# The last part of a Mamba2 and mixture-of-experts layer: who makes the scale, who adds the residual when, and which queue loads and stores

## Chip, cores and metric

The kernel runs on one core of a Trainium2 chip. The metric is the device time of one execution in microseconds; the median of three runs of the kernel before is 1321.91 us (1321.75 to 1323.96).

## What is computed

Two layers one after the other on x of 2 x 4096 tokens with 256 features, each between two layer norms with a residual: a Mamba2 block, then a mixture of 64 experts (8 chosen for each token, 128 places for each expert) beside a shared expert. The change touches only the last lines of the second layer: the sum of the routed and the shared part, its layer norm, and the addition to x.

```python
def _layernorm(x, axis=-1, eps=1e-05):
    m = jnp.mean(x, axis=axis, keepdims=True)
    v = jnp.var(x, axis=axis, keepdims=True)
    return (x - m) / jnp.sqrt(v + eps)
...
gu = x @ shared_gate_up_w
shared = _silu(gu[:, :Is]) * gu[:, Is:] @ shared_down_w
shared = shared * jax.nn.sigmoid(x @ shared_gate_w)
...
y = out_e[e_flat, slot] * w_flat[:, None]
y = jnp.where((pos < CAPACITY)[:, None], y, jnp.zeros_like(y))
y = y.reshape(T, TOP_K, H).sum(axis=1)
return (y + shared).reshape(B, S, H)
...
x = x + _layernorm(_L0_attn_ref(_layernorm(x, axis=-1), ...), axis=-1)
x = x + _layernorm(_L0_ffn_ref(_layernorm(x, axis=-1), ...), axis=-1)
```

## The kernel before

The tokens are worked in 32 steps of 128 tokens of both batches. The kernel has three stages, each a block in which the five engines run instruction lists of their own, and in which only semaphores order one engine against another: a preparation; the Mamba2 layer; and the experts. x stays in SBUF throughout (`x_all`).

The stage of the experts has two parts. In the first, the 64 experts run in 16 rounds of four, and the shared expert's work for steps 0 to 23 runs between them. GpSimd scatters the experts' rows into a table in HBM (`routed_d`) with adding transfers. The shared part of steps 0 to 15 is kept in SBUF (`shared`), that of steps 16 to 23 in HBM (`shared_d`).

The **last part**, which the change is about, starts when the scatters are done. It has two things to do. First, the shared expert for steps 24 to 31, called tiles t = 0 to 7. A tile's normalized and transposed x (`xt`, from `xnt_d`) is loaded by SP into one of two buffers. ACT copies its high part (`xt_hi`) and DVE makes the low part (`xt_lo`, L1920): `split_tile`, ahead of the tile's own lap by one. PE makes four up-projections (parts 0 to 3, into banks 1 to 4), ACT the silu of each, DVE the product with the gate (L1948, L1950, L1975, L1996), ACT the high part of the product (`act_hi`), DVE the low part (`act_lo`, the last L2018), and PE the down-projection, one tile later.

Second, sum, norm and residual of all 32 steps, four in each of eight laps n: steps 2n, 2n+1, n+16 and n+24, to which the code gives the numbers k = 1, 3, 2 and 0. Tile n+24 is that of k = 0, so the shared expert runs LEAD = 3 laps ahead: lap n works on tile t = n+3, laps -3 to -1 on tiles alone, and laps 5 to 7 have none left. In a lap, a step goes this way: SP loads its routed sums (`load_sums`, into `routed[:, k]`; for k = 2 the shared part as well, `load_later`); the sum is made (k = 0 and 2 by DVE at L1934 and L1981; k = 1 and 3 by GpSimd's `stored_sums`, two laps ahead, for laps 0 to 4, and by DVE at L1941 and L1966 for laps 5 to 7); DVE takes mean and variance (`bn_stats`, `bn_aggr`, the last of a lap at L2014); GpSimd adds epsilon and takes the power -1/2 (scale, `frs`), first for k = 0 (L2110, L2112), then for the other three at once (L2115, L2117); DVE makes the shift, -mean x scale, in the next lap (L1958, L1960); ACT normalizes in place, two instructions for each step (L1742, L1747, L1757, L1763); GpSimd adds the result to x (L2120, L2123, L2126, L2129); SP stores (`store`).

What sets the order is the list of each engine, written out by hand. On GpSimd a lap is: scale of lap n, the four residuals of lap n, sums for lap n+2. On SP it is: loads for lap n+1 as soon as the sums of lap n have emptied the buffers, tile n+5 between them, and the stores of lap n-1 between those. ACT and DVE begin a lap with `split_tile(n+4)`, which waits for that tile's load. The sums are kept in a buffer of two laps (`f_sum`).

Of the kernel before, what the change touches and what calls it, by code (L numbers as in the profile page):

```python
# [66 lines left out]
def build(nc, x_d, w_in_d, conv_w_d, conv_b_d, dt_bias_d, a_log_d, d_d, norm_w_d, w_out_d,  # L67
# [8 lines left out]
    with ctx:  # L76
# [1179 lines left out]
        f_sum = view(2, 4, NB, DM)  # L1256
# [7 lines left out]
        act_hi, act_lo = ([sb(f"act_{part}{v}", [P, FS // P, NB * P], F32R) for v in range(2)] for part in ("hi", "lo"))  # L1264
        row_of = sb("row_of", [P, NE], U32)
# [40 lines left out]
        f_mean0, f_mean123 = sem("f_mean0"), sem("f_mean123")  # L1306
        f_var0, f_var123 = sem("f_var0"), sem("f_var123")
        f_scale0, f_scale123 = sem("f_scale0"), sem("f_scale123")
        f_shift0, f_shift123 = sem("f_shift0"), sem("f_shift123")
# [41 lines left out]
        with nc.Block() as block:  # L1351
            @block.sync
            def _(eng):
# [77 lines left out]
                for n in range(9):  # L1431
                    if n < 7:
                        eng.wait_ge(f_added1, n + 1)
                        load_sums(1, 2 * n + 2, routed_loaded1)
                        eng.wait_ge(f_added3, n + 1)
                        load_sums(3, 2 * n + 3, routed_loaded3)
                        if n + LEAD + 2 < 8:
                            eng.wait_ge(m_xt_split, n + LEAD + 9)
                            load_tile(n + LEAD + 2)
                        eng.wait_ge(f_added0, n + 1)  # L1440
                        load_sums(0, n + 25, routed_loaded0)
                    if n > 0:
                        eng.wait_ge(f_ready1, n)
                        store(2 * n - 2, out_stored1)
                        eng.wait_ge(f_ready3, n)
                        store(2 * n - 1, out_stored3)
                        eng.wait_ge(f_ready2, n)
                        store(n + 15, out_stored2)
                    if n < 7:
                        eng.wait_ge(f_added2, n + 1)  # L1450
                        load_later(n + 1)
                        load_sums(2, n + 17, routed_loaded2)
                    if n > 0:
                        eng.wait_ge(f_ready0, n)
                        store(n + 23, out_stored0)
# [153 lines left out]
            def _(eng):  # L1609
# [109 lines left out]

                split_tile(0)  # L1720
                for n in range(-LEAD, 9):
# [3 lines left out]
                    if t < 8:  # L1725
# [11 lines left out]
                        copy(act_hi[t % 2][:, 1], bank[2][:, NB * P:2 * NB * P]).then_inc(m_act_high1, 1)  # L1737
                    if 0 < n:
                        v = (n - 1) % 2
                        eng.wait_ge(f_shift123, n)  # L1740
                        for b in range(NB):
                            last = nc.scalar.activation(f_sum[:, v, 1, b, :], f_sum[:, v, 1, b, :], ACT.Identity, bias=fshift[:, v, 1, b:b + 1], scale=frs[:, v, 1, b:b + 1])  # L1742
                        last.then_inc(f_normed1, 1)
                    if 0 < n:
                        v = (n - 1) % 2
                        for b in range(NB):
                            last = nc.scalar.activation(f_sum[:, v, 3, b, :], f_sum[:, v, 3, b, :], ACT.Identity, bias=fshift[:, v, 3, b:b + 1], scale=frs[:, v, 3, b:b + 1])  # L1747
                        last.then_inc(f_normed3, 1)
# [5 lines left out]
                    if 0 < n:  # L1754
                        v = (n - 1) % 2
                        for b in range(NB):
                            last = nc.scalar.activation(f_sum[:, v, 2, b, :], f_sum[:, v, 2, b, :], ACT.Identity, bias=fshift[:, v, 2, b:b + 1], scale=frs[:, v, 2, b:b + 1])  # L1757
                        last.then_inc(f_normed2, 1)
                    if 0 < n:
                        v = (n - 1) % 2  # L1760
                        eng.wait_ge(f_shift0, n)
                        for b in range(NB):
                            last = nc.scalar.activation(f_sum[:, v, 0, b, :], f_sum[:, v, 0, b, :], ACT.Identity, bias=fshift[:, v, 0, b:b + 1], scale=frs[:, v, 0, b:b + 1])  # L1763
                        last.then_inc(f_normed0, 1)
                    if t < 8:
# [4 lines left out]
            def _(eng):  # L1770
# [152 lines left out]
                for n in range(-LEAD, 9):  # L1923
                    t, v, u = n + LEAD, n % 2, (n - 1) % 2
                    if t + 1 < 8:
                        split_tile(t + 1)
                    if 0 <= n < 8:
# [3 lines left out]
                        if n > 1:  # L1931
                            eng.wait_ge(f_ready0, n - 1)
                        for b in range(NB):
                            last = nc.vector.scalar_tensor_tensor(f_sum[:, v, 0, b, :], bank[OUT[n % 4]][:, b * DM:(b + 1) * DM], shared_tanh[:, b, 24 + n:25 + n],  # L1934
                                                                  routed[:, 0, b, :], ALU.mult, ALU.add)
                        last.then_inc(f_added0, 1)
                        if n >= 8 - LEAD:
                            eng.wait_ge(routed_loaded1, 16 * n + 16)
                            if n > 1:
                                eng.wait_ge(f_ready1, n - 1)  # L1940
                            nc.vector.tensor_tensor(f_sum[:, v, 1], routed[:, 1], shared[:, :, 2 * n, :], ALU.add).then_inc(f_added1, 1)  # L1941
                        eng.wait_ge(f_added1, n + 1)
                        for b in range(NB):
                            last = nc.vector.bn_stats(fst[:, v, 1, b, :], f_sum[:, v, 1, b, :])
# [6 lines left out]
                    if 0 <= n < 8:  # L1951
                        eng.wait_ge(f_added0, n + 1)
                        for b in range(NB):
                            last = nc.vector.bn_stats(fst[:, v, 0, b, :], f_sum[:, v, 0, b, :])
                        last.then_inc(f_stats0, 1)
                    if 0 < n:
                        eng.wait_ge(f_scale123, n)
                        nc.vector.scalar_tensor_tensor(fshift[:, u, 1:4], fmv[:, u, 1:4, :, 0], -1.0, frs[:, u, 1:4], ALU.mult, ALU.mult).then_inc(f_shift123, 1)  # L1958
                        eng.wait_ge(f_scale0, n)
                        nc.vector.scalar_tensor_tensor(fshift[:, u, 0], fmv[:, u, 0, :, 0], -1.0, frs[:, u, 0], ALU.mult, ALU.mult).then_inc(f_shift0, 1)  # L1960
                    if 0 <= n < 8:
                        if n >= 8 - LEAD:
                            eng.wait_ge(routed_loaded3, 16 * n + 16)
                            if n > 1:
                                eng.wait_ge(f_ready3, n - 1)
                            nc.vector.tensor_tensor(f_sum[:, v, 3], routed[:, 3], shared[:, :, 2 * n + 1, :], ALU.add).then_inc(f_added3, 1)  # L1966
                        eng.wait_ge(f_added3, n + 1)
                        for b in range(NB):
                            last = nc.vector.bn_stats(fst[:, v, 3, b, :], f_sum[:, v, 3, b, :])
# [6 lines left out]
                    if 0 <= n < 8:  # L1976
                        eng.wait_ge(routed_loaded2, 16 * n + 16)
                        eng.wait_ge(later_loaded, 16 * n + 16)
                        if n > 1:
                            eng.wait_ge(f_ready2, n - 1)  # L1980
                        nc.vector.tensor_tensor(f_sum[:, v, 2], routed[:, 2], later_shared, ALU.add).then_inc(f_added2, 1)  # L1981
# [15 lines left out]
                    if 0 <= n < 8:  # L1997
                        eng.wait_ge(f_added2, n + 1)
                        for b in range(NB):
                            last = nc.vector.bn_stats(fst[:, v, 2, b, :], f_sum[:, v, 2, b, :])  # L2000
# [5 lines left out]
                        last.then_inc(f_mean0, 1)  # L2006
# [3 lines left out]
                    if 0 <= n < 8:  # L2010
# [4 lines left out]
                        last.then_inc(f_mean123, 1)  # L2015
# [5 lines left out]
            def _(eng):  # L2021
# [72 lines left out]
                def stored_sums(n):  # L2094
                    eng.wait_ge(routed_loaded1, 16 * n + 16)
                    if n > 1:
                        eng.wait_ge(f_ready1, n - 1)
                    nc.gpsimd.tensor_tensor(f_sum[:, n % 2, 1], routed[:, 1], shared[:, :, 2 * n, :], ALU.add).then_inc(f_added1, 1)
                    eng.wait_ge(routed_loaded3, 16 * n + 16)
                    if n > 1:  # L2100
                        eng.wait_ge(f_ready3, n - 1)
                    nc.gpsimd.tensor_tensor(f_sum[:, n % 2, 3], routed[:, 3], shared[:, :, 2 * n + 1, :], ALU.add).then_inc(f_added3, 1)
# [3 lines left out]
                for n in range(8):  # L2106
                    v = n % 2
                    eng.wait_ge(f_mean0, n + 1)
                    eng.nop(nofuse=True)
                    nc.gpsimd.tensor_scalar(fve[:, v, 0], fmv[:, v, 0, :, 1], EPS, None, ALU.add).then_inc(f_var0, 1)  # L2110
                    eng.wait_ge(f_var0, n + 1)
                    nc.gpsimd.tensor_tensor(frs[:, v, 0], fve[:, v, 0], minus_half[:, :], ALU.pow).then_inc(f_scale0, 1)  # L2112
                    eng.wait_ge(f_mean123, n + 1)
                    eng.nop(nofuse=True)
                    nc.gpsimd.tensor_scalar(fve[:, v, 1:4], fmv[:, v, 1:4, :, 1], EPS, None, ALU.add).then_inc(f_var123, 1)  # L2115
                    eng.wait_ge(f_var123, n + 1)
                    nc.gpsimd.tensor_tensor(frs[:, v, 1:4], fve[:, v, 1:4], minus_half[:, :].unsqueeze(1).broadcast_to([P, 3, NB]), ALU.pow).then_inc(f_scale123, 1)  # L2117
                    eng.wait_ge(f_normed1, n + 1)
                    x_now = of_step(x_all, 2 * n)
# [42 lines left out]
```

## Time and profile before

| | us |
|---|---|
| median of three runs | 1321.91 |
| the profiled execution, by its own time | 1329.72 |
| its span in the trace | 1327.7 |

| engine | busy us | share of the span |
|---|---|---|
| PE | 1185.0 | 89% |
| DVE | 943.1 | 71% |
| ACT | 913.1 | 69% |
| POOL (GpSimd) | 928.9 | 70% |

The profile is one execution, taken by the hardware profiler. Times in the rows count from the start of the span; a row of a timeline gives start and length in us, the engine, the line of the kernel, the operation and what it writes and reads. "x2" is two instructions merged to one row. In square brackets stands how long the engine was idle before the row and what ended it. SPq is the list of SP, in which the issues of transfers stand; the transfer itself goes on after the issue, until it lands. Everything that lies in this one block of memory is named `experts_arena`: the sums, the scales, the loaded tiles. The last part runs from about 1206 us to the end of the span.

### The profile page before, as it was taken

How to read it: one execution, taken by the hardware profiler on the slowest of the kernel's cores; microseconds unless marked ns; L12 is line 12 of the kernel's file. 1: busy time of each engine (PE TensorE's matmuls, PEld its weight loads, DVE VectorE, ACT ScalarE, POOL GpSimd, SP SyncE). 2: the span in 40 equal slices, each digit the busy share in tenths (PEclk: the TensorE clock that was granted, in tenths of full speed). 3: DMA queues.
4: the chain of work that ended last, by engine and by line, in shares of the span. 5: the costliest groups of instructions: out<-in, count | busy, mean ns of one | idle time of the engine just before them, and what ended most of it. 6: DMA issues, size and time to landing. Idle time of an engine off the chain costs nothing. (4 is left out here: it accounts for less than half of the span.)

```text
span 1327.7 us, 27660 instructions
## 1 busy us (share of the span) xinstructions
PE 1185.0 (89%) x8420; PEld 1061.5 (80%) x8420; DVE 943.1 (71%) x3214; ACT 913.1 (69%) x2013; POOL 928.9 (70%) x1153
## 2 busy tenths in 40 slices
PE   1899999999999999999999998399889989998960
PEld 1778888888888888888888887299888988898960
DVE  3788988989989989989989886444434343443884
ACT  2688998988988988988989886334534343443553
POOL 1578887777777778778778777256666666663586
PEclk9899999999999999999999998599999999999985
DMA  3801011011011010110110100257676767664575
GB/s 123 293 9 33 28 41 44 28 47 36 28 47 36 30 53 28 32 51 28 39 44 28 33 30 23 94 159 179 149 172 158 171 158 176 162 152 109 172 225 166
DMA packets 113927, 119.91 MB, mean 90 GB/s; under 512 B 20880, under 2 KB 100048, under 8 KB 113872
## 3 DMA queue, kind: packets, MB, share of 16 engines
q1 hardware_dynamic: 99536, 96.16, 23.1%
q0 software_dynamic: 14336, 23.08, 9.3%
q8 instruction: 27, 0.44, 0.1%
q14 instruction: 28, 0.23, 0.1%
HBM read 70.63 MB, written 48.56 MB: 90 GB/s over the span
## 5 line engine op out<-in xcount | busy, mean ns | idle before, releaser
L1108 POOL TENSOR_TENSOR mamba_arena<-mamba_arena 128x512 f32<-128x512 f32 (+2 forms) x384 | 379.3, 998 | 149.5 <-DVE mamba_arena L862 118.5
L862 DVE TENSOR_TENSOR mamba_arena<-bank,mamba_arena 128x512 f32<-128x512 f32 (+2 forms) x352 | 168.1, 490 | 36.5 <-POOL mamba_arena L1108 14.3
L502 PE MATMUL bank<-identity,mamba_arena 128*128 128x128 f32 x704 | 110.7, 277 | 28.8 <-ACT mamba_arena L713 27.1
L502 PEld LDWEIGHTS bank<-identity,mamba_arena 128*128 128x128 f32 x704 | 86.4, 146 | 49.5 <-ACT mamba_arena L713 28.7
L1469 PE MATMUL bank<-xt_hi,wsgu_hi 128*128 128x256 f32 x384 | 114.4, 298 | 8.0 <-DVE xt_lo L1845 2.7
L1469 PE MATMUL bank<-xt_lo,wsgu_hi 128*128 128x256 f32 x384 | 109.6, 286 | 0.0
L1469 PE MATMUL bank<-xt_hi,wsgu_lo 128*128 128x256 f32 x384 | 109.6, 286 | 0.0
L709 ACT ACTIVATE mamba_arena<-bank 128x512 f32<-128x512 f32 x192 | 100.2, 539 | 9.8 <-PE bank L502 7.3
L1469 PEld LDWEIGHTS bank<-xt_hi,wsgu_hi 128*128 128x128 f32 x384 | 74.0, 193 | 9.9 <-DVE xt_lo L1845 3.3
L862 DVE TENSOR_TENSOR mamba_arena<-bank_s,mamba_arena 128x1024 f32<-128x1024 f32 x64 | 78.4, 1225 | 4.5 <-ACT bank_s L723 2.8
L713 ACT ACTIVATE mamba_arena<-x_all,mamba_arena 128x256 f32 (+1 forms) x128 | 69.4, 595 | 11.0 <-DVE mamba_arena L862 11.0
L1469 PEld LDWEIGHTS bank<-xt_lo,wsgu_hi 128*128 128x128 f32 x384 | 74.0, 193 | 0.4
L1469 PEld LDWEIGHTS bank<-xt_hi,wsgu_lo 128*128 128x128 f32 x384 | 73.9, 192 | 0.0
L644 PEld LDWEIGHTS bank<-mamba_arena 128*128 128x128 f32 x256 | 47.3, 194 | 33.2 <-ACT mamba_arena L812 19.5
L1108 POOL TENSOR_TENSOR mamba_arena<-mamba_arena,minus_half 128x2 f32<-128x2 f32 x96 | 68.2, 711 | 7.8
L1108 POOL TENSOR_TENSOR run_moving<-run_t,head_of 64x512 fp32r<-64x512 f32 x64 | 66.3, 1036 | 10.1 <-ACT run_t L817 7.6
L644 PE MATMUL bank<-mamba_arena 128*128 128x256 f32 x256 | 65.0, 398 | 1.4
L524 PEld LDWEIGHTS bank<-mamba_arena 128*128 128x128 f32 x256 | 48.5, 190 | 20.3 <-issue 14.9
L613 PE MATMUL bank<-mamba_arena 128*128 128x64 f32 x512 | 62.4, 276 | 1.5 <-DVE chosen L862 1.5
L613 PEld LDWEIGHTS bank<-mamba_arena 128*128 128x128 f32 x512 | 61.3, 196 | 1.9 <-issue 1.9
L546 PE MATMUL bank<-mamba_arena 128*128 128x64 f32 x512 | 60.8, 272 | 0.0
L524 PE MATMUL bank<-mamba_arena 128*128 128x256 f32 x256 | 60.6, 379 | 0.2 <-ACT mamba_arena L709 0.2
(384 smaller groups left out, 4356.5 us busy)
## 6 DMA issues: line engine op xcount, KB each, us to landing
experts_arena<-in_egu SPq DMA_DIRECT2D x64, 256.0 KB, 3.7
routed_sum<-zeros SPq DMA_DIRECT2D x1, 8320.0 KB, 29.3
x_all<-in_x SPq DMA_DIRECT2D x32, 256.0 KB, 2.8
token_table<-mamba_arena SPq DMA_DIRECT2D x64, 128.0 KB, 1.7
normed_transposed<-mamba_arena SPq DMA_DIRECT2D x32, 256.0 KB, 2.0
experts_arena<-normed_transposed SPq DMA_DIRECT2D x32, 256.0 KB, 3.6
experts_arena<-in_edown SPq DMA_DIRECT2D x64, 128.0 KB, 3.1
experts_arena<-routed_sum SPq DMA_DIRECT2D x32, 256.0 KB, 3.8
```

The lines of the kernel that those rows point to most:

```text
L502: return nc.tensor.transpose(out, in_, identity[:, :])
L524: last = nc.tensor.matmul(bank[0][:, 1 * DM:2 * DM], yt[:, 1, c, :], w_out[:, c, :], start=c == 0, stop=c == KI - 1)
L546: last = nc.tensor.matmul(bank[5][:, h * HD:(h + 1) * HD], decay[:, 0, h, :], xdt[:, 0, h, :], start=True, stop=True)
L613: last = nc.tensor.matmul(bank[2][:, h * HD:(h + 1) * HD], decay[:, 1, h, :], xdt[:, 1, h, :], start=True, stop=True)
L644: last = nc.tensor.matmul(bank[0][:, 0 * DM:1 * DM], yt[:, 0, c, :], w_out[:, c, :], start=c == 0, stop=c == KI - 1)
L709: return nc.scalar.activation(out, in_, ACT.Copy)
L713: last = nc.scalar.activation(out[:, b, :], x[b], ACT.Identity, bias=shift[:, b:b + 1], scale=scale[:, b:b + 1])
L862: return nc.vector.tensor_tensor(out, a, b, op)
L1108: return nc.gpsimd.tensor_tensor(out, a, b, op)
L1469: last = nc.tensor.matmul(out[:, f * 256:(f + 1) * 256], w[:, k, columns], x[:, k, :], start=n == 0, stop=n == len(parts) - 1)
```

## The change

- GpSimd makes the scale of all four steps of a lap with one power over eight columns, and the shift too: a multiplication of the mean by -1 beside the addition of epsilon, and a product behind the power. DVE's two shift instructions go.
- GpSimd adds the residuals of lap n-1 behind scale and shift of lap n, and then makes the sums for lap n+2 as before. There is a ninth turn for the last residuals.
- The sums have a buffer of three laps. The third lies in `act_s`, which the last part doesn't use.
- The loads of sums leave SP's list but for those of lap 0. ACT issues them: those of k = 1, 3 and 0 ahead of its first normalization, `load_later` and that of k = 2 behind its last.
- SP's list for the last part is now, for each lap: the load of tile n+5 (laps 0 to 2), then the four stores, each behind the wait for its residual.

```diff
-        f_sum = view(2, 4, NB, DM)
+        f_sums = [view(4, NB, DM) for _ in range(2)]
...
+        f_sums.append(act_s[:, :, :, :].rearrange("p v c t -> p (v c t)").rearrange("p (s b d) -> p s b d", s=4, b=NB))
...
# SP
-                for n in range(9):
-                    if n < 7:
-                        eng.wait_ge(f_added1, n + 1)
-                        load_sums(1, 2 * n + 2, routed_loaded1)
-                        eng.wait_ge(f_added3, n + 1)
-                        load_sums(3, 2 * n + 3, routed_loaded3)
-                        if n + LEAD + 2 < 8:
-                            eng.wait_ge(m_xt_split, n + LEAD + 9)
-                            load_tile(n + LEAD + 2)
-                        eng.wait_ge(f_added0, n + 1)
-                        load_sums(0, n + 25, routed_loaded0)
-                    if n > 0:
-                        eng.wait_ge(f_ready1, n)
-                        store(2 * n - 2, out_stored1)
...
+                for n in range(8):
+                    if n + LEAD + 2 < 8:
+                        eng.wait_ge(m_xt_split, n + LEAD + 9)
+                        load_tile(n + LEAD + 2)
+                    eng.wait_ge(f_ready1, n + 1)
+                    store(2 * n, out_stored1)
+                    eng.wait_ge(f_ready3, n + 1)
+                    store(2 * n + 1, out_stored3)
+                    eng.wait_ge(f_ready2, n + 1)
+                    store(n + 16, out_stored2)
+                    eng.wait_ge(f_ready0, n + 1)
+                    store(n + 24, out_stored0)
...
# ACT
+                    if 0 <= n < 7:
+                        eng.wait_ge(f_added1, n + 1)
+                        load_sums(1, 2 * n + 2, routed_loaded1)
+                        eng.wait_ge(f_added3, n + 1)
+                        load_sums(3, 2 * n + 3, routed_loaded3)
+                        eng.wait_ge(f_added0, n + 1)
+                        load_sums(0, n + 25, routed_loaded0)
                     if 0 < n:
                         v = (n - 1) % 2
-                        eng.wait_ge(f_shift123, n)
+                        f_now = f_sums[(n - 1) % 3]
+                        eng.wait_ge(f_shift, n)
...
+                    if 0 <= n < 7:
+                        eng.wait_ge(f_added2, n + 1)
+                        load_later(n + 1)
+                        load_sums(2, n + 17, routed_loaded2)
...
# DVE
-                for n in range(-LEAD, 9):
-                    t, v, u = n + LEAD, n % 2, (n - 1) % 2
+                for n in range(-LEAD, 8):
+                    t, v, f_now = n + LEAD, n % 2, f_sums[n % 3]
...
-                        if n > 1:
-                            eng.wait_ge(f_ready0, n - 1)
...
+                        if n > 2:
+                            eng.wait_ge(f_ready0, n - 2)
...
-                    if 0 < n:
-                        eng.wait_ge(f_scale123, n)
-                        nc.vector.scalar_tensor_tensor(fshift[:, u, 1:4], fmv[:, u, 1:4, :, 0], -1.0, frs[:, u, 1:4], ALU.mult, ALU.mult).then_inc(f_shift123, 1)
-                        eng.wait_ge(f_scale0, n)
-                        nc.vector.scalar_tensor_tensor(fshift[:, u, 0], fmv[:, u, 0, :, 0], -1.0, frs[:, u, 0], ALU.mult, ALU.mult).then_inc(f_shift0, 1)
...
# GpSimd
+                def scale_and_shift(n):
+                    v = n % 2
+                    eng.wait_ge(f_mean, n + 1)
+                    eng.nop(nofuse=True)
+                    nc.gpsimd.tensor_scalar(fve[:, v], fmv[:, v, :, :, 1], EPS, None, ALU.add).then_inc(f_var, 1)
+                    nc.gpsimd.tensor_scalar(fshift[:, v], fmv[:, v, :, :, 0], -1.0, None, ALU.mult).then_inc(f_var, 1)
+                    eng.wait_ge(f_var, 2 * n + 2)
+                    nc.gpsimd.tensor_tensor(frs[:, v], fve[:, v], minus_half[:, :].unsqueeze(1).broadcast_to([P, 4, NB]), ALU.pow).then_inc(f_scale, 1)
+                    eng.wait_ge(f_scale, n + 1)
+                    nc.gpsimd.tensor_tensor(fshift[:, v], fshift[:, v], frs[:, v], ALU.mult).then_inc(f_shift, 1)
+
+                def add_residual(n):
+                    f_now = f_sums[n % 3]
+                    for k, step, normed, ready in ((1, 2 * n, f_normed1, f_ready1), (3, 2 * n + 1, f_normed3, f_ready3),
+                                                   (2, n + 16, f_normed2, f_ready2), (0, n + 24, f_normed0, f_ready0)):
+                        eng.wait_ge(normed, n + 1)
+                        x_now = of_step(x_all, step)
+                        nc.gpsimd.tensor_tensor(x_now, x_now, f_now[:, k], ALU.add).then_inc(ready, 1)
...
+                for n in range(9):
+                    if n < 8:
+                        scale_and_shift(n)
+                    if n > 0:
+                        add_residual(n - 1)
                     if n + 2 < 8 - LEAD:
                         stored_sums(n + 2)
```

## Rows read from the trace of the kernel before

**Rows 1.** Windows of two laps: us, length, busy (instructions) by engine, clock, transfers.
```profile
core 0: us, PE busy (x) PEld busy (x) DVE busy (x) ACT busy (x) POOL busy (x), PEclk, DMA share, GB/s
...
1252.00:1263.40 11.40, 10.57 (x87) 10.20 (x87) 9.47 (x31) 7.11 (x19) 9.83 (x11) 1.00 0.74 232
...
1285.60:1294.90 9.30, 5.04 (x24) 4.74 (x23) 7.13 (x23) 4.04 (x8) 7.73 (x10) 0.68 0.82 256
```

**Rows 2.** Waits of the last part from 1223 us: total, times, longest.
```profile
ACT experts_arena L1742 <- DVE experts_arena L1958: 24.9, 7, 5.2
POOL x_all L2120 <- ACT experts_arena L1742: 13.4, 8, 3.6
```

**Rows 3.** Timeline of DVE: start, length, line, operation, count.
```profile
1241.72 0.68 DVE L1920 TENSOR_TENSOR xt_lo<-experts_arena,xt_hi 128x512 fp32r<-128x512 f32 x1
...
1243.76 0.41 DVE L1948 TENSOR_TENSOR bank<-bank,silu_s 128x256 f32<-128x256 f32 x1
...
1248.76 0.43 DVE L1996 TENSOR_TENSOR bank<-bank,silu_s 128x256 f32<-128x256 f32 x1 [0.18 <-ACT silu_s L1751]
...
1250.22 0.24 DVE L2014 BATCH_NORM_AGGREGATE experts_arena<-experts_arena 128x2 f32<-128x6 f32 x2
...
1251.79 0.95 DVE L1920 TENSOR_TENSOR xt_lo<-experts_arena,xt_hi 128x512 fp32r<-128x512 f32 x1
...
1263.05 1.00 DVE L1920 TENSOR_TENSOR xt_lo<-experts_arena,xt_hi 128x512 fp32r<-128x512 f32 x1
...
1295.02 0.88 DVE L1934 SCALAR_TENSOR_TENSOR experts_arena<-bank_s,shared_tanh,experts_arena 128x256 f32<-128x256 f32 x2 [1.91 <-POOL x_all L2129]
...
1298.22 0.68 DVE L1966 TENSOR_TENSOR experts_arena<-experts_arena 128x512 f32<-128x512 f32 x1
...
1308.85 1.47 DVE L1981 TENSOR_TENSOR experts_arena<-experts_arena 128x512 f32<-128x512 f32 x1
...
1311.34 0.25 DVE L2014 BATCH_NORM_AGGREGATE experts_arena<-experts_arena 128x2 f32<-128x6 f32 x2
```

**Rows 4.** Timeline of POOL, same columns.
```profile
1193.68 0.95 POOL L2090 DMA_INDIRECT experts_arena<-token_table,gather_now  x1 [0.30 <-issue]
...
1266.01 0.22 POOL L2110 TENSOR_SCALAR experts_arena<-experts_arena 128x2 f32<-128x2 f32 x1
1266.32 0.71 POOL L2112 TENSOR_TENSOR experts_arena<-experts_arena,minus_half 128x2 f32<-128x2 f32 x1
...
1267.35 1.35 POOL L2117 TENSOR_TENSOR experts_arena<-experts_arena,minus_half 128x6 f32<-128x6 f32 x1
...
1274.76 1.08 POOL L2098 TENSOR_TENSOR experts_arena<-experts_arena 128x512 f32<-128x512 f32 x1
...
1317.41 1.09 POOL L2120 TENSOR_TENSOR x_all<-x_all,experts_arena 128x512 f32<-128x512 f32 x1 [1.40 <-ACT experts_arena L1742]
...
1320.55 1.09 POOL L2129 TENSOR_TENSOR x_all<-x_all,experts_arena 128x512 f32<-128x512 f32 x1
```

**Rows 5.** Timeline of SP's list: issues of transfers; x3 is three in a row.
```profile
1223.14 1.40 SPq L1411 DMA_DIRECT2D experts_arena<-routed_sum  x3
...
1241.22 0.47 SPq L1408 DMA_DIRECT2D experts_arena<-normed_transposed  x1
...
1255.18 0.52 SPq L1408 DMA_DIRECT2D experts_arena<-normed_transposed  x1
```

**Rows 6.** From issue to landing in the last part: tiles (first), loads of sums (second).
```profile
DMA to landing us min/median/max: 2.6/3.6/5.6
...
DMA to landing us min/median/max: 2.8/3.7/5.4
```

**Rows 7.** Timeline of ACT in lap 1: first normalization, silu 3, copy of part 3, tile.
```profile
1246.39 1.09 ACT L1742 ACTIVATE experts_arena<-experts_arena 128x256 f32<-128x256 f32 x2
...
1248.36 0.37 ACT L1751 ACTIVATE silu_s<-bank 128x256 f32<-128x256 f32 x1
...
1250.86 0.38 ACT L1611 ACTIVATE act_hi<-bank 128x256 fp32r<-128x256 f32 x1
1251.12 0.64 ACT L1611 ACTIVATE xt_hi<-experts_arena 128x512 fp32r<-128x512 f32 x1
```

More of the change, by code:

```diff
@@ L1746, in _ @@
                         for b in range(NB):
-                            last = nc.scalar.activation(f_sum[:, v, 3, b, :], f_sum[:, v, 3, b, :], ACT.Identity, bias=fshift[:, v, 3, b:b + 1], scale=frs[:, v, 3, b:b + 1])
+                            last = nc.scalar.activation(f_now[:, 3, b, :], f_now[:, 3, b, :], ACT.Identity, bias=fshift[:, v, 3, b:b + 1], scale=frs[:, v, 3, b:b + 1])
                         last.then_inc(f_normed3, 1)
@@ L1756, in _ @@
                         for b in range(NB):
-                            last = nc.scalar.activation(f_sum[:, v, 2, b, :], f_sum[:, v, 2, b, :], ACT.Identity, bias=fshift[:, v, 2, b:b + 1], scale=frs[:, v, 2, b:b + 1])
+                            last = nc.scalar.activation(f_now[:, 2, b, :], f_now[:, 2, b, :], ACT.Identity, bias=fshift[:, v, 2, b:b + 1], scale=frs[:, v, 2, b:b + 1])
                         last.then_inc(f_normed2, 1)
@@ L1760, in _ @@
                         v = (n - 1) % 2
-                        eng.wait_ge(f_shift0, n)
                         for b in range(NB):
-                            last = nc.scalar.activation(f_sum[:, v, 0, b, :], f_sum[:, v, 0, b, :], ACT.Identity, bias=fshift[:, v, 0, b:b + 1], scale=frs[:, v, 0, b:b + 1])
+                            last = nc.scalar.activation(f_now[:, 0, b, :], f_now[:, 0, b, :], ACT.Identity, bias=fshift[:, v, 0, b:b + 1], scale=frs[:, v, 0, b:b + 1])
                         last.then_inc(f_normed0, 1)
+                    if 0 <= n < 7:
+                        eng.wait_ge(f_added2, n + 1)
+                        load_later(n + 1)
+                        load_sums(2, n + 17, routed_loaded2)
                     if t < 8:
@@ L2005, in _ @@
                             last = nc.vector.bn_aggr(fmv[:, v, 0, b, :], fst[:, v, 0, b, :])
-                        last.then_inc(f_mean0, 1)
+                        last
                     if t < 8:
@@ L2014, in _ @@
                             last = nc.vector.bn_aggr(fmv[:, v, 2, b, :], fst[:, v, 2, b, :])
-                        last.then_inc(f_mean123, 1)
+                        last.then_inc(f_mean, 1)
                     if t < 8:
```

87 lines of the change are left out of this document (28 added, 59 removed).

## The prediction

> **What bounds the kernel now.** I read the table of windows first, one window for each lap of the last part's loop. In the lap from 1252.0 to 1263.4 us PE, DVE and POOL are all busy for most of 11.4 us, POOL for 9.83; in the lap from 1285.6 to 1294.9 PE has its last tile behind it, and POOL is still busy for 7.73 of 9.3 us [rows 1]. The waits name the cycle: ACT stands 24.9 us in seven places before the first normalization of a lap, until DVE has made the shift, and POOL stands 13.4 us in eight before the first residual addition, until ACT has normalized [rows 2]. So a lap is a chain through POOL: scale, shift on DVE, normalization on ACT, four residual additions, sums for a later lap, scale again. DVE's split of the next tile shows its length: 1251.79 and 1263.05, 11.26 us apart; in the laps without a tile the same chain is shorter (1295.02 begins one of them) [rows 3]. The last residual addition ends at 1320.55 + 1.09 = 1321.64 [rows 4]; the span ends 6.1 us later, with the last store.
>
> **What the change takes off that chain.** The shift goes from DVE to POOL, and the residuals of lap n-1 are added behind the scale of lap n, when ACT has long normalized them. So the two waits above go. POOL's work for a lap is then: two small multiplications and additions at 0.31 from start to start, the power for eight columns, 1.35 + (1.35 - 0.71) x 2/4 = 1.67 from the rows for six and two columns, and a small product, 0.3: in all 2.6 us of scale; four residual additions 1317.41 to 1321.64 = 4.23 us; two sums, 2 x 1.08 = 2.2 us as long as POOL makes them [rows 4]. That is 9.0 us, and it is no longer what ends last.
>
> **What it puts in the way: the tile loads.** SP keeps the loads of the tiles for the shared expert, and now issues in each lap: tile n+5, then the four stores of lap n, each behind the wait for its residual. The load of tile 6 (lap 1) therefore stands behind the last store of lap 0, whose residuals POOL adds only behind the scale of lap 1; tile 7 stands likewise behind lap 1. Before, they left at 1241.22 and 1255.18 [rows 5]. ACT's high part of tile 6 is the first instruction of lap 2 on ACT, and everything of that lap on ACT, DVE and PE queues behind it. (Tile 5 leaves in lap 0 ahead of any store and costs nothing.)
>
> Prices: an issue is 1.40/3 = 0.47 us [rows 5]; from issue to landing a tile takes 3.6 us (2.6 to 5.6) and a load of sums 3.7 (2.8 to 5.4) [rows 6].
>
> What an issue costs on ACT no row shows, as ACT issues none before. Five a lap move there. From below it is nothing, if ACT's arithmetic covers it; from above POOL's 0.95 us for an indirect one [rows 4]. I take SP's 0.47, a plain transfer of the same size and nearest in kind. The Trainium skill, DMA: Bandwidth & Descriptors, section Issuing engines are not separate DMA queues, says that starting transfers on several engines saves only the sequencer's time for it, usually little beside the transfer; with the roughly 50 ns for dispatch that its section Anatomy of one DMA gives for GpSimd's path the time would come out some 6 us under my forecast. No run here shows it.
>
> **First wait (tile 6).** ACT reaches the slot of the first normalization of lap 1 at 1246.39 [rows 7]. Now three issues come first (1.41), then steps 1 and 3 are normalized (1248.36 - 1246.39 = 1.97), then silu 3 to DVE's product (0.40) and from there to DVE's last aggregate 1250.22 + 0.24 - 1248.76 = 1.70 [rows 3, 7]: 1251.9. POOL must first make the sums for lap 2, whose second load leaves ACT at 1246.86; the first lands at 1250.1, two sums later it is 1252.3. This is later, so scale 1 runs 1252.3 to 1254.9, the residuals of lap 0 to 1259.1, SP issues one store (0.47 and a hand-over, 0.55) and then the tile, which lands 3.6 later: 1263.3. ACT's high part, 0.64 [rows 7], then lets DVE's split start at 1263.95. It was 1251.79: 12.2 us late.
>
> **Second wait (tile 7).** From split to split: to the end of ACT's copy of part 1, 2.04 (1241.72 to 1243.76, a lap with no collision at its start) + 0.42 for the product, its hand-over 0.09 and three slots of ACT at 0.27, 3.36; issues 1.41, normalizations 1.97, 0.40, 1.70: the last aggregate is at 8.84 [rows 3, 7]. The sums for lap 3: 3.36 + 3.7 + 2.2 = 9.26, later again. Scale 2.6, residuals 4.23, store 0.55, landing 3.6, high part 0.64: 20.9 us for the lap, 9.6 more than 11.26. Tile 7's split begins at 1284.85, 21.8 late. In each wait DVE and ACT stand still for about 9.8 us, as their own work in lap 1 ends at 1246.39 + 1.41 + 1.97 + 2.50 + 0.94 + 0.93 = 1254.1 (the last three are explained under lap 3) and in lap 2 11.1 us after the split. PE may come back from its idle time at a lower clock, as in the window with 0.68 [rows 1], but the longest work that a lap waits for from it, the up-projection of part 3, has over 3 us of slack behind it in my order of events, so it costs nothing.
>
> **The laps without a wait.** Lap 3 is ACT's: 3.36 + 1.41 + 1.97, then silu 3 to the copy of part 3 is 2.50 (1248.36 to 1250.86), two issues 0.94, the copy and DVE's difference to the next lap 0.93 (1250.86 to 1251.79): 11.1 us [rows 3, 7]; lap 4 starts at 1295.95. It has no tile to split, 0.68 less: 10.4, lap 5 starts at 1306.4. In laps 5 to 7 DVE makes the sums itself: from its first addition to the end of the sum of step 3 it takes 1298.22 + 0.68 - 1295.02 = 3.9; the two short shifts that go from it I set against collisions with POOL. Only then may ACT issue two loads, the second 0.47 later, and it lands 3.7 after that: 8.1 us, and the next lap begins with that very load. Two such laps bring lap 7 to 1322.6. There the sum of step 2 waits for its load, which ACT issues behind two issues and four normalizations: 3.9 + 0.94 + 3.94 + 0.47 + 3.7 = 12.95 after lap 6 began, 4.85 into lap 7. From that sum to the last aggregate took 1311.34 + 0.25 - 1308.85 = 2.74, with a collision with POOL in it; I take 2.4: 1329.9. The engines' transfers bound these laps too: nine of 262 kB each, 2.36 MB, at 256 GB/s for a share of 0.82, thus 312 GB/s when all are busy, 7.6 us [rows 1], a little less than the lap.
>
> **The end.** Behind the last aggregate POOL now has scale 2.6, the residuals of lap 6, 4.23, and those of lap 7, 4.23, as they stand in one order: 11.06 us, beside which ACT's last normalizations (3.94) are hidden. 1329.9 + 11.1 = 1341.0, against 1321.64: 19.3 us late. The profiled execution took 1329.72 us (span 1327.7 and 2.0 around it), so the sum for it is 1349.0; the median of the runs shown is 7.8 us under that execution, and I put the same 19.3 us on it: 1321.91 + 19.3 = 1341.2, in round numbers 1341.
>
> **Ends of the range.** With issues on ACT free, the first two waits shrink by 0.5 each (the sums' second load leaves that much sooner), laps 3 and 4 by 2.35 each, the rest by about 1.5: -7. With 0.95 each: +1, +1, +2.4, +2.4, +2.5: +9.5. Both tiles landing in 2.6 give -2, in 5.6 +4. So 1331 to 1353.
>
> **Rivals.**
> The tile is there in time (the other side): if tiles 6 and 7 had landed before ACT asks, laps 1 to 4 would be ACT's 12.3 (to 1254.1), 11.1, 11.1 and 10.4, laps 5 and 6 8.1, lap 7 7.25 and the end 11.06: last residual at 1321.2, 0.4 us sooner, time 1321.5; with free issues POOL's 9.0 us would bound the laps and it would be about 1314. It decides if the residuals of lap 0 end before about 1250, so that the tile lands by 1254. For it: SP has nothing else to issue for most of a lap; against it: the residuals are ordered behind scale 1, which needs DVE's end of lap 1, 1250.46 even before. Chance 0.05.
> Issues on ACT are dear, 0.95 us as POOL's: 1350. For it: nothing on ACT shows a price; against it: SP's rows. Chance 0.10.
> The transfers bound laps 5 to 7: the share of 0.82 is for it, and if these laps stay at the 9.3 of before the time is 1341 + 3 x 1.2 = 1345. Against it, 312 GB/s leave room for a lap of 7.6. Chance 0.09.
>
> **How the numbers follow.** My forecast, two waits for a tile, has 0.76, alone 1333 to 1349; the two dear cases lie inside 1331 to 1353. 0.2% is 2.6 us, what a measurement can tell from no change. All cases but the first rival are slower by far more: 0.95. The first rival splits between no change (0.02, issue at 0.47) and faster (0.03).
>
> **What would show it.** In the changed profile the loads of tiles 6 and 7 stand on SP directly behind the store of step n+24 of the lap before, near 1260 and 1281; DVE's split stands idle about 10 us twice, released through ACT's high part by a transfer of the tile; POOL no longer waits before the first residual addition; and behind DVE's last aggregate come eight residual additions. It is wrong if the tile loads leave before 1250, if these two idle times are missing or short, or if laps 3 and 4 last much longer than 11 us, which would put the price on ACT's issues.

## The result and the profile after

The changed kernel takes 1339.55 us (median of four runs, 1334.23 to 1342.3) against 1321.83 us for the kernel before, beside it: 1.0119 times as long, 95% interval 1.0093 to 1.0145. It is slower, by 17.7 us; 1341.0 was forecast. Timed again with the first experiments it took 1334.54 us (six runs, 1332.88 to 1340.08) against 1322.3: 1.0096, interval 1.0075 to 1.0118.

The two profiled executions of it, 1338.52 and 1333.94 us, show where they differ: lap 1 begins at 1236.29 us in the one and at 1232.36 in the other, and from there to the end of the last residual they take 94.38 and 93.73. So the stretch ahead of lap 1 makes most of that difference. The change touches only lap 0 of it, and lap 0 takes 9.70 us in both kernels. The last part is therefore better compared by its own length, counted from DVE's split at the start of lap 1 to the end of the last residual addition. These are four executions, one row each: before, before in another execution, after, after in another.

```profile
1241.72:1321.64 79.92, 40.50 (x311) 39.25 (x309) 57.10 (x191) 42.84 (x98) 65.13 (x69) 0.79 0.65 207
```
```profile
1234.93:1314.85 79.92, 39.53 (x311) 38.36 (x309) 57.12 (x191) 42.84 (x98) 65.13 (x69) 0.79 0.64 206
```
```profile
1236.29:1330.67 94.38, 42.30 (x311) 41.54 (x309) 53.49 (x175) 43.20 (x98) 65.12 (x71) 0.74 0.55 179
```
```profile
1232.36:1326.09 93.73, 42.36 (x311) 41.60 (x309) 53.37 (x175) 43.11 (x98) 64.52 (x71) 0.74 0.55 178
```

The columns are those of [rows 1]. The change costs 14.46 and 13.81 us here, where the forecast's sum said 19.3. The engines have nearly the same work as before: DVE is busy 3.6 us less (16 instructions fewer), PE 1.8 us more with as many instructions, at a lower mean clock (0.74 from 0.79). What grew is time in which they wait. (The execution from which all the forecast's rows were read took 7.8 us more than its median; both executions of the kernel before have 79.92 in this part, so that excess lay ahead of it.)

**Lap by lap.** The same table for the kernel after, laps 1 to 7 and the end:

```profile
1236.29:1257.14 20.85, 16.90 (x143) 16.70 (x141) 8.78 (x29) 7.34 (x18) 12.07 (x15) 1.00 0.46 152
1257.14:1276.54 19.40, 10.16 (x72) 9.99 (x72) 8.07 (x29) 6.96 (x18) 8.70 (x10) 0.78 0.42 136
1276.54:1286.05 9.51, 4.94 (x26) 4.97 (x27) 7.98 (x28) 6.56 (x17) 2.97 (x5) 0.54 0.44 139
1286.05:1295.06 9.01, 5.67 (x48) 5.47 (x47) 7.38 (x29) 6.17 (x15) 7.87 (x9) 1.00 0.64 213
1295.06:1303.85 8.79, 4.62 (x24) 4.42 (x24) 6.96 (x22) 3.54 (x8) 8.06 (x9) 0.72 0.78 256
1303.85:1312.05 8.20, 0.00 (x0) 0.00 (x0) 6.89 (x21) 3.51 (x9) 7.47 (x9) 0.50 0.84 268
1312.05:1319.54 7.49, 0.00 (x0) 0.00 (x0) 7.42 (x21) 5.07 (x11) 7.26 (x6) 0.50 0.60 203
1319.54:1330.67 11.13, 0.00 (x0) 0.00 (x0) 0.00 (x0) 4.05 (x8) 10.73 (x12) 0.50 0.50 168
```

Laps 1 and 2 took 10.07 and 11.26 us before [rows 3] and take 20.85 and 19.40 now, of which DVE is busy for 8.78 and 8.07. The waits of the last part, which answer to [rows 2], say for what (engine, tile and line <- who ended the wait: us in all, times, longest):

```profile
DVE xt_lo L1922 <- ACT xt_hi L1596: 19.4, 2, 9.8
...
ACT xt_hi L1596 <- DMA experts_arena<-normed_transposed: 19.0, 2, 9.6
...
ACT experts_arena L1741 <- POOL experts_arena L2113: 5.2, 2, 4.7
POOL experts_arena L2108 <- DVE experts_arena L2013: 4.9, 7, 1.0
```

Of the two waits of before, POOL's 13.4 us for the first normalization are gone. ACT's 24.9 us for the shift are down to 5.2, and 4.7 of these lie behind the last lap (L2113 is the shift, now on POOL). In laps 5 and 6 ACT now stands 5.6 and 4.7 us ahead of its issues instead, until DVE has made the sum of step 3. DVE and ACT wait twice for the load of a tile instead. SP's queue and POOL's timeline show why the load is late (start and length in us; they answer to [rows 5] and [rows 4]):

```profile
1250.10 3.52 SPq L1412 DMA_DIRECT2D out<-x_all  x4
1253.67 0.47 SPq L1406 DMA_DIRECT2D experts_arena<-normed_transposed  x1
1269.36 3.52 SPq L1412 DMA_DIRECT2D out<-x_all  x4
1272.92 0.47 SPq L1406 DMA_DIRECT2D experts_arena<-normed_transposed  x1
```
```profile
1246.42 0.26 POOL L2108 TENSOR_SCALAR experts_arena<-experts_arena 128x8 f32<-128x8 f32 x1 [1.05 <-DVE experts_arena L2013]
1246.75 0.24 POOL L2109 TENSOR_SCALAR experts_arena<-experts_arena 128x8 f32<-128x8 f32 x1
1247.07 1.67 POOL L2111 TENSOR_TENSOR experts_arena<-experts_arena,minus_half 128x8 f32<-128x8 f32 x1
1248.82 0.21 POOL L2113 TENSOR_TENSOR experts_arena<-experts_arena 128x8 f32<-128x8 f32 x1
1248.98 4.23 POOL L2121 TENSOR_TENSOR x_all<-x_all,experts_arena 128x512 f32<-128x512 f32 x4
```

Each row of four issues on SP is four stores, one behind each residual of the lap before, and right behind the fourth stands the tile. The residuals of lap 0 end at 1253.21; the issue of tile 6 starts at 1253.67, ACT's high part at 1256.48, DVE's split at 1257.14. Tile 7 follows the same way.

### The profile page after: what moved, and what is told of

Read it like the earlier page. It is cut to its first block and busy times, and to the rows that moved or that the text cites. A ratio compares the mean times of both kernels' runs of the same rounds, so it can differ in the third digit from the quotient of the medians.

```text
span 1336.8 us, 27633 instructions
## 1 busy us (share of the span) xinstructions
PE 1187.5 (89%) x8420; PEld 1064.1 (80%) x8420; DVE 939.0 (70%) x3198; ACT 914.3 (68%) x2013; POOL 928.5 (69%) x1153
## 5 line engine op out<-in xcount | busy, mean ns | idle before, releaser
L1454 PEld LDWEIGHTS bank<-xt_hi,wsgu_hi 128*128 128x128 f32 x384 | 75.1, 196 | 24.9 <-issue 18.1
```

The lines of the kernel that those rows point to most:

```text
L1454: last = nc.tensor.matmul(out[:, f * 256:(f + 1) * 256], w[:, k, columns], x[:, k, :], start=n == 0, stop=n == len(parts) - 1)
```

## The experiments

**The tiles ahead of the stores.** The change as it is, but SP issues the loads of tiles 5, 6 and 7 before it waits for any residual.

```diff
+                for n in range(3):
+                    eng.wait_ge(m_xt_split, n + LEAD + 9)
+                    load_tile(n + LEAD + 2)
                 for n in range(8):
-                    if n + LEAD + 2 < 8:
-                        eng.wait_ge(m_xt_split, n + LEAD + 9)
-                        load_tile(n + LEAD + 2)
                     eng.wait_ge(f_ready1, n + 1)
```

> The changed kernel with one edit: SP issues tiles 5, 6 and 7 ahead of all stores of the last part, each as soon as its buffer is free. Theory (two waits for a tile): both idle stretches of ACT before the high part of a tile, 9.45 and 9.59 us, go, and DVE's splits of tiles 6 and 7 come some 9.7 us sooner each; laps 1 to 4 then last 9 to 11 us each. Time 1339.6 - 19.4 = 1320, within 3 us of it, about the time of the kernel before. Rival (the tile is not the cause, but ACT's issues or POOL's later residuals are, and the tile's wait only covers them): the idle time comes back in front of another instruction of lap 2 or 3, and the time stays above 1333.

Measured: 1318.18 us (eight runs), 0.9961 of the kernel before, interval 0.9946 to 0.9976. Both waits for a tile are gone, and with them 16.4 us of the second timing of the change. What is left of the change is faster than before: the last part takes 75.15 us, from 79.92. Laps 2 to 6 give back 7.0 us (9.80, 9.60, 8.92, 8.27 and 8.83, where before took 11.26, 11.88, 10.84, 9.25 and 9.24); lap 1, which now holds the issues of ACT, costs 1.2, and lap 7 with the eight residuals behind it 1.1.

**One tile only.** Tiles 5 and 6 go early, tile 7 stays behind the stores of lap 1 (the loop above runs to 2, and `if n == 2` keeps the load in the loop of stores).

> The changed kernel with tile 6 issued ahead of all stores and tile 7 left where the change put it, behind the stores of lap 1. Theory: one wait of some 9.6 us is left, in front of the high part of tile 7, and the time lies half way, 1339.6 - 9.7 = 1330 (1327 to 1333). Rival (the first wait moves what the second would have cost, so that one wait less brings little or all): near 1339 or near 1320.

Measured: 1327.36 us (ten runs), 1.0029, interval 1.0014 to 1.0044. One wait, its row first below, with 9.7 us.

**The same order of SP in the kernel before.** Nothing else of the change: only the loads of tiles 6 and 7 move behind the stores of SP's laps 1 and 2.

```diff
-                        if n + LEAD + 2 < 8:
+                        if n == 0:
                             eng.wait_ge(m_xt_split, n + LEAD + 9)
                             load_tile(n + LEAD + 2)
...
                     if n > 0:
                         eng.wait_ge(f_ready0, n)
                         store(n + 23, out_stored0)
+                    if 0 < n and n + LEAD + 2 < 8:
+                        eng.wait_ge(m_xt_split, n + LEAD + 9)
+                        load_tile(n + LEAD + 2)
```

> The kernel before with one edit: the loads of tiles 6 and 7 go to the end of SP's laps 1 and 2, behind the four stores there (residuals of laps 0 and 1). Theory: this part of the change alone makes it slower, but by less than in the changed kernel, as its residuals are not a lap late: the last residual of lap 0 ends at 1252.2, tile 6 leaves about 1253.1 and lands 3 to 3.6 us later, 5 us after ACT asks for it; POOL's chain has some slack there, so each of the two tiles costs about 4 us, time 1322 + 8 = 1330 (1326 to 1333). Rival (a late tile is hidden by POOL's chain): no change from before, 1322.

Measured: 1328.81 us (six runs), 1.005, interval 1.0033 to 1.0066. Rows of the waits, of the kernel with one late tile and then of this one:

```profile
DVE xt_lo L1925 <- ACT xt_hi L1599: 9.7, 1, 9.7
```
```profile
DVE xt_lo L1923 <- ACT xt_hi L1614: 12.8, 2, 6.5
ACT xt_hi L1614 <- DMA experts_arena<-normed_transposed: 12.4, 2, 6.3
```

So the place of the tile loads behind the stores is enough by itself to make a kernel slower. The last part takes 87.89 us, 8.0 more than before, which is about 4 for each tile, as expected. It costs less than in the kernel after, as here the residuals of a lap are added in that lap: tile 6 leaves at 1244.30, 11.4 us after the split that begins lap 1 (1232.89), in the kernel after 17.4 (1253.67 - 1236.29).

**The change unaltered, again**, beside these three on one chip.

> The changed kernel unaltered, for a narrower interval and a second trace. Theory: the two waits of some 9.6 us stand in this trace as well, within 1 us; time 1337 to 1342, and from run to run it moves with the part ahead of the last part, not with the laps. Rival (the waits hang on when transfers land in one execution): the waits differ by several us.

Measured: 1334.54 us, below the 1337 to 1342 that were expected, with the same two waits (9.61 and 9.79 us). By lengths of the last part the series is 75.15 us (tiles early), 84.26 (one late), 93.73 (both late): each wait is worth 9.1 to 9.5 us.

**Residuals in their own lap.** What makes the first experiment faster than before? I held that it was the scale of four steps with its shift on POOL, and that the later residuals mattered little. Here, with the tiles early, only the order of POOL goes back.

```diff
-                for n in range(9):
-                    if n < 8:
-                        scale_and_shift(n)
-                    if n > 0:
-                        add_residual(n - 1)
+                for n in range(8):
+                    scale_and_shift(n)
+                    add_residual(n)
                     if n + 2 < 8 - LEAD:
                         stored_sums(n + 2)
```

> The changed kernel with the tiles issued first (as in the first experiment, 1318.2) and POOL's residual additions back in their own lap, right behind its scale. Theory (with the tiles in time ACT's list sets laps 1 to 4, and POOL's order is worth little): normalizations 2 and 3 come about 1 and 2.4 us later than there, as POOL's lap grows to scale 2.6 + 1.25 for ACT + 4.5 + sums 2.2, and the end gets 3.1 us shorter, as no residuals of lap 6 stand before those of lap 7: 1317 (1315 to 1320). Rival (the residuals one lap later are what made that kernel faster than before): back at 1322 or above.

Measured: 1323.95 us (twelve runs) against 1323.89, ratio 1.0007, interval 0.9992 to 1.0022; the last part takes 81.95 us, from 75.15 with the tiles early. My theory fell: without the later residuals nothing is gained, and the last part is 2.0 us longer than that of the kernel before (79.92). POOL's timeline of one lap shows the old chain back; the waits below it are ACT's and POOL's in the whole last part, for those laps whose sums lie in `experts_arena`:

```profile
1247.35 0.26 POOL L2108 TENSOR_SCALAR experts_arena<-experts_arena 128x8 f32<-128x8 f32 x1
...
1249.75 0.54 POOL L2113 TENSOR_TENSOR experts_arena<-experts_arena 128x8 f32<-128x8 f32 x1
1251.50 2.13 POOL L2121 TENSOR_TENSOR x_all<-x_all,experts_arena 128x512 f32<-128x512 f32 x2 [1.21 <-ACT experts_arena L1741]
1254.00 2.14 POOL L2121 TENSOR_TENSOR x_all<-x_all,experts_arena 128x512 f32<-128x512 f32 x2 [0.37 <-ACT experts_arena L1756]
1256.09 1.54 POOL L2098 TENSOR_TENSOR experts_arena<-experts_arena 128x512 f32<-128x512 f32 x1
1257.59 1.09 POOL L2102 TENSOR_TENSOR experts_arena<-experts_arena 128x512 f32<-128x512 f32 x1
1258.77 0.25 POOL L2108 TENSOR_SCALAR experts_arena<-experts_arena 128x8 f32<-128x8 f32 x1
```
```profile
ACT experts_arena L1741 <- POOL experts_arena L2113: 18.4, 5, 5.5
...
POOL x_all L2121 <- ACT experts_arena L1741: 10.3, 6, 3.4
```

With the laps whose sums lie in the third buffer, `act_s`, these waits are 25.4 us in seven places and 12.7 in eight, near the 24.9 and 13.4 of before. From scale to scale it is 1258.77 - 1247.35 = 11.42 us, and POOL never waits for anything but ACT in it: a chain, as before. In the first experiment the same rows are, with the residuals of the lap before:

```profile
1252.96 0.25 POOL L2108 TENSOR_SCALAR experts_arena<-experts_arena 128x8 f32<-128x8 f32 x1 [0.37 <-DVE experts_arena L2013]
...
1255.52 4.23 POOL L2121 TENSOR_TENSOR x_all<-x_all,experts_arena 128x512 f32<-128x512 f32 x4
1260.24 1.09 POOL L2098 TENSOR_TENSOR experts_arena<-experts_arena 128x512 f32<-128x512 f32 x1 [0.49 <-DMA experts_arena<-routed_sum]
1261.29 1.09 POOL L2102 TENSOR_TENSOR experts_arena<-experts_arena 128x512 f32<-128x512 f32 x1
1262.74 0.25 POOL L2108 TENSOR_SCALAR experts_arena<-experts_arena 128x8 f32<-128x8 f32 x1 [0.37 <-DVE experts_arena L2013]
```

9.78 us, and POOL waits for DVE's last aggregate: the scale no longer ends the lap. The wait for ACT went with the order, not with the merged scale.

**The residuals of lap 6 on DVE.** Behind DVE's last aggregate POOL has eight additions. Here DVE, which has nothing left then, makes four of them (tiles early; a semaphore of its own tells SP).

```diff
+                for k, step, normed in ((1, 12, f_normed1), (3, 13, f_normed3), (2, 22, f_normed2), (0, 30, f_normed0)):
+                    eng.wait_ge(normed, 7)
+                    x_now = of_step(x_all, step)
+                    nc.vector.tensor_tensor(x_now, x_now, f_sums[0][:, k], ALU.add).then_inc(d_ready, 1)
...
-                    if n > 0:
+                    if n > 0 and n != 7:
                         add_residual(n - 1)
```

> The changed kernel with the tiles issued first, and DVE, which is idle by then, adds the residuals of lap 6 instead of POOL. Theory: behind the last aggregate POOL has scale 2.6 and then follows ACT's four normalizations, the last addition ends 1.1 us behind the last of them: the end shrinks from 11.1 to 7.9 us, time 1318.2 - 3.2 = 1315 (1313 to 1317). Rival (DVE's additions and POOL's collide and POOL loses what it was spared): 1318.

Measured: 1314.98 us (six runs), beside 1323.89 for the kernel before: 0.9939, interval 0.9923 to 0.9956, so faster than both kernels. DVE's four additions, and POOL beside and behind them:

```profile
1301.80 2.47 DVE L2021 TENSOR_TENSOR x_all<-x_all,experts_arena 128x512 f32<-128x512 f32 x4
```
```profile
1302.04 0.52 POOL L2112 TENSOR_SCALAR experts_arena<-experts_arena 128x8 f32<-128x8 f32 x1 [0.32 <-DVE experts_arena L2013]
...
1306.67 4.23 POOL L2125 TENSOR_TENSOR x_all<-x_all,experts_arena 128x512 f32<-128x512 f32 x4 [1.20 <-ACT experts_arena L1741]
```

The end, behind DVE's last aggregate, is 1310.90 - 1301.88 = 9.0 us, from 11.1; 7.9 was expected. Of the 4.23 taken from POOL, 1.2 come back as a wait for ACT's first normalization, which the eight additions had covered, and 0.8 as a slower scale (1302.04 to 1305.46 instead of 2.6), while DVE's additions run beside it.

**More issues on ACT.** The tiles early, and in laps 0 to 6 ACT issues five more small loads (1 KB each, into a buffer that nothing reads): three behind the three ahead of the first normalization, two at the lap's end.

```diff
                         load_sums(0, n + 25, routed_loaded0)
+                        more_issues(5 * n, 5 * n + 3)
...
                         load_sums(2, n + 17, routed_loaded2)
+                        more_issues(5 * n + 3, 5 * n + 5)
```

> The changed kernel with the tiles issued first, and on ACT five more issues in each of laps 0 to 6, of small loads that nothing uses (two columns of a tile into a scratch): three behind the three ahead of the first normalization, two behind the two at the end of a lap. It measures what an issue costs on ACT. What the trace of the changed kernel says: ACT stands 0.8 to 0.9 us for the first three together, as ACT's queue takes issues while ACT still computes, and nothing for the other two. So the three more cost their full length, about 1.3 us in each of laps 1 to 4, the two more nothing: +5 us, 1323 (1321 to 1326). As I priced it in the prediction, 0.47 for each of five: +9.4 or more, 1328. If all hide: 1318.

Measured: 1324.15 us (twelve runs) beside 1323.89 for the kernel before: 1.001, interval 0.9995 to 1.0026. The last part takes 80.12 us, 5.0 more than with the tiles early and nothing added; lap 0, ahead of it, takes 11.19 us instead of 9.70. Lap 1 takes as long as without them (11.31 and 11.29), laps 2 to 4 1.6 to 2.0 more each. ACT's timeline, first of the kernel after (three issues, then two), then of this one (six, then four; the first normalization is L1749 here). ACTq is ACT's list, in which the issues stand:

```profile
1259.98 0.37 ACTq L1706 DMA_DIRECT2D experts_arena<-routed_sum  x1
1259.98 0.38 ACT L1726 ACTIVATE silu_s<-bank 128x256 f32<-128x256 f32 x1
1260.25 0.39 ACT L1596 ACTIVATE act_hi<-bank 128x256 fp32r<-128x256 f32 x1
1260.39 1.00 ACTq L1706 DMA_DIRECT2D experts_arena<-routed_sum  x2
1261.44 1.09 ACT L1741 ACTIVATE experts_arena<-experts_arena 128x256 f32<-128x256 f32 x2 [0.80 <-issue]
1262.44 0.59 ACT L1746 ACTIVATE experts_arena<-experts_arena 128x256 f32<-128x256 f32 x1
1262.53 0.35 ACTq L1709 DMA_DIRECT2D experts_arena<-shared_rows  x1
```
```profile
1253.72 1.09 ACTq L1709 DMA_DIRECT2D experts_arena<-routed_sum  x2
1254.84 1.60 ACTq L1716 DMA_DIRECT2D extra<-normed_transposed  x3
1256.49 0.60 ACT L1749 ACTIVATE experts_arena<-experts_arena 128x256 f32<-128x256 f32 x1 [2.54 <-issue]
1256.77 0.33 ACTq L1712 DMA_DIRECT2D experts_arena<-shared_rows  x1
```

The first issue starts with the silu, the next two beside the copy; ACT stands still for 0.80 us of their 1.4. The two at the lap's end leave while the normalizations still run, and cost nothing, even with two more. In lap 0, which has no normalizations, four there leave ACT idle for 1.31 us. The three added ones ahead of the normalization have no arithmetic left to lie beside: 2.54 us of idle time, 1.7 more, which is the 1.60 of their row.

**The kernel before, once more**, for the length of its last part.

> The kernel before unaltered, for a second trace of it. From DVE's split of lap 1 to the end of the last residual addition it took 79.9 us in the trace that the prediction was read from. Theory: the same length here within 0.5 us, and the 7.8 us by which that profiled execution was longer than the median lie ahead of lap 1. Rival: the last part itself was slow in that execution, and is some us shorter here.

Measured: 1322.95 us, with the 79.92 us shown at the start.

## Why the prediction was right, and where it missed

**The mechanism: shown.** The forecast put the loss on the loads of tiles 6 and 7 behind the stores of the lap before. Both stand there in SP's queue; taking them out turns slower into faster, taking one out leaves half, and putting them late into the kernel before makes that one slower. DVE's split was to stand idle about 9.8 us twice: 9.65 and 9.79. That this length came out so well is in part luck, as two misses cancel in it: the split of the late tile came 1.4 and 1.5 us sooner than forecast, and DVE's own work in these laps ended 1.2 and 1.5 sooner (after 11.20 and 9.60 us, where 12.4 and 11.1 were forecast). POOL was to wait no more ahead of the first residual: no such row is left. The scale was priced 2.6 us, and is 2.56 (1246.42 to 1248.98); four residuals 4.23, and are 4.23 where DVE stands still; the end 11.06, and is 11.13. PE's lower clock was to cost nothing: in lap 3 its granted clock is 0.54, near the lower of its two levels (1.2 of 2.4 GHz), after some 9 us of standing idle, and the lap takes 9.51 us; with the tiles early it is 1.00, and the lap takes 9.60.

**The term that was mis-sized: issues on ACT.** Three issues were taken at 1.41 us ahead of the first normalization and two at 0.94 at the lap's end, one after another with ACT's arithmetic. In laps 1 to 4 the three left ACT idle for 0.80 to 1.09 us, the two not at all. Laps 3 and 4, forecast at 11.1 and 10.4, took 9.51 and 9.01: 3.0 us of the 4.9 by which the sum (99.3 us from lap 1's split to the last residual) missed the 94.38. The price of an issue was rightly chosen (the 28 loads of sums on ACT's queue took 0.37 to 1.58 us, median 0.48, where 0.47 was forecast); the step that failed is adding it to ACT's time, when most of it lies beside what the engine computes. The two ends named for this term, free and 0.47, hold the truth between them. The Trainium skill, Perfetto Trace Analysis, section DVE / Act Engine Instruction, says that the sequencer hands an instruction to a wait queue and is then ready for the next one; the row of an issue that starts with the silu at 1259.98 agrees, as the copy at 1260.25 stands ahead of it in ACT's list. The dispatch price that the forecast cited from the Trainium skill, DMA: Bandwidth & Descriptors, section Anatomy of one DMA, some 50 ns on GpSimd's path, is not what ACT's queue shows, 0.35 us at the least in the kernel after; the total by it, some 6 us under the forecast, came near for another reason, the overlap.

**Laps 1 and 2: right in kind, 2.9 us too long.** They were forecast at 22.23 (1263.95 - 1241.72) and 20.9 and took 20.85 and 19.40. A tile needed 2.8 and 3.0 us from issue to ACT's start, where 3.6, the median of the rows, was taken: 1.4 in both laps together. Most of the rest is the scale, which began 0.5 and 0.7 us sooner after the split. It was said to wait for the sums for the lap after, whose loads leave ACT. In both laps these sums ended before DVE's last aggregate, for which POOL waits instead (1.05 us in the row at 1246.42): the first of their loads took 2.8 us from issue to POOL's start in both laps (1240.43 to 1243.22 in lap 1), where 3.7 was taken.

**Laps 5 and 6: 0.8 too short.** 8.1 each was forecast, 8.79 and 8.20 measured. In lap 5 the sum of step 3 ended 4.25 us after the lap began, where 3.9 was taken: DVE's addition took 1.43 us beside POOL's residuals (its row stands in the last section), 0.68 in the rows of before, and the forecast had set collisions with POOL against two short shifts. The load behind it landed 4.54 us later, where 4.17 was taken.

**The rivals.** Tile in time: its condition didn't hold. It needed the residuals of lap 0 to end by about 1250, which is 8.3 us after the split of lap 1 (1241.72); they ended 16.9 us after it (1253.21 - 1236.29). As a kernel of its own it is the first experiment, 1318.2, between the 1321.5 and 1314 given for it. Dear issues (0.95 us): the median is 0.48. Single issues at the end of a lap took longer, in the kernel after 1.58 us for the one at 1262.92, but ACT computed beside it without a gap, so that it cost ACT nothing. Transfers as the bound of laps 5 to 7: these laps move 203 to 268 GB/s in after; with the tiles early one moves 292, so they were not at their limit.

**The total.** 1341.0 lies 1.4 us from the first median and 6.5 from the second. The last part says that the sum was 4.9 us too high; that the first median came so close is in part luck, and owes it to what lies ahead of lap 1. The ends of the range don't add up as written: 1341 - 7 - 2 is 1332 and 1341 + 9.5 + 4 is 1354.5, where 1331 and 1353 stand, and the terms for dear issues make 9.3, not 9.5. No conclusion hangs on that.

**Left open.** The merged scale, the shift on POOL and the issues on ACT were not run apart from each other; together, without the later residuals, they gained nothing (1.0007 in time, 2.0 us more in the last part). Where in the stretch ahead of lap 1 single executions differ by several us was not looked into.

## What to carry to other kernels

When work is put one lap later on one engine, look through every in-order list for what stands behind a wait for that work: here a load for the next lap stood behind four stores, and two such waits cost 18.6 us where the shorter chain gains 4.8. Loads that feed the next lap belong ahead of stores that nobody waits for. What breaks a chain between two engines is the order, giving each a lap of distance; the rest of this change, while the chain stayed closed, gained nothing.

## What the runs showed of the hardware

ACT's queue issues transfers while ACT computes, so an issue costs ACT what its arithmetic does not cover: 0.80 to 1.09 us for three, nothing for two at a lap's end beside four normalizations, but the full 1.60 us for three more behind the first three. Four additions of 128x512 on POOL take 4.23 us beside an idle DVE and up to 6.32 beside DVE's own sums (lap 7, tiles early), as the first row shows; the second is DVE's sum of step 3 in lap 5 of the kernel after, beside POOL's residuals:

```profile
1290.59 6.32 POOL L2121 TENSOR_TENSOR x_all<-x_all,act_s 128x512 f32<-128x512 f32 x4
```
```profile
1297.88 1.43 DVE L1963 TENSOR_TENSOR act_s<-experts_arena 128x512 f32<-128x512 f32 x1
```

The Trainium skill, SBUF — State Buffer, section SBUF: two separate sides, says that a DVE instruction with two inputs from SBUF and a GpSimd instruction that reads SBUF exclude each other for whole instructions. These two rows agree: DVE's addition beside POOL's took 1.43 us, which is its own 0.68 and 0.75 more, within the 1.06 that one addition of POOL takes. Beside POOL's power over eight columns the rows show no such wait: in the kernel after it runs from 1294.72 to 1296.39, and DVE's addition that starts at 1295.84 takes its 0.68.
